# Set-up of edge visits in blocks of 128, inside the program of the layers

### Which function is being tuned?

```python
def layer(h_in, p):
    Wl, asl, adl, Wel, ael, bl, gl, bel = p
    h = h_in @ Wl
    a = (h @ asl)[src_f] + (h @ adl)[dst_f] + ea_f @ (Wel @ ael)
    a = jnp.where(a > 0, a, 0.2 * a)
    m = jax.ops.segment_max(a, dst_f, num_segments=n)
    ea = jnp.exp(a - m[dst_f])
    denom = jax.ops.segment_sum(ea, dst_f, num_segments=n)
    alpha = ea / denom[dst_f]
    out = jax.ops.segment_sum(h[src_f] * alpha[:, None], dst_f, num_segments=n) + bl
    mu = jnp.mean(out, axis=-1, keepdims=True)
    var = jnp.var(out, axis=-1, keepdims=True)
    return (out - mu) * jax.lax.rsqrt(var + 1e-05) * gl + bel, None
h, _ = jax.lax.scan(layer, x, (W, att_src, att_dst, W_e, att_edge, bias, ln_gamma, ln_beta))
return _layernorm(x + h)
```

### What does the change do?

Visits are set up in 13 blocks of 128, one visit to a partition on all 128, in two passes of 7 and 6 blocks. There is one program: the set-up's instructions stand inside the engines' streams of the second program, and the set-up's arrays lie in the second half of the ring. x is loaded in four parts by ScalarE's queue at the start. The order is: weights and tile starts, transform of layer 0 beside the gathers of the chunks' integers, source columns of the first pass, then masks between and beside the 20 items. `struct` is bf16. The masks' stores and the loads of the first superblocks' rows are issued between the items. The slots of the second half of the ring are given free when the masks are stored. The diff, cut to its core:

```diff
+NBK = -(-NV // P)
+NVB = NBK * P
+PASSES = [(0, 7), (7, NBK)]
+PB = 7
+X_PARTS = [(0, 4), (4, 16), (16, 32), (32, NT)]
...
-    struct = nc.dram_tensor("struct", (NV, NFIELD * P), FP32).ap()
-    rdrows = nc.dram_tensor("rdrows", (NV, P), BF16).ap()
+    struct = nc.dram_tensor("struct", (NVB, NFIELD * P), BF16).ap()
+    rdrows = nc.dram_tensor("rdrows", (NVB, P), BF16).ap()
...
-                    for hh in range(2):
-                        rows = struct[hh * HS * G:(hh + 1) * HS * G, :].rearrange("(s r) f -> r s f", r=G)
-                        sp.wait_ge(masks_made, hh + 1)
-                        for f, n in enumerate(["rf", "rb", "of", "ob", "rd"]):
-                            sp.dma_start(rows[:, :, f * P:(f + 1) * P], a[n][:, :, :]).then_inc(masks_stored, 16)
-                        sp.dma_start(rdrows[hh * HS * G:(hh + 1) * HS * G, :].rearrange("(s r) f -> r s f", r=G),
-                                     rdnar[:, :, :]).then_inc(masks_stored, 16)
...
-                    pool.wait_ge(chunks_known, 1)
-                    for hh in range(2):
-                        if hh:
-                            pool.wait_ge(half_used, 1)
-                        for s in range(HS):
-                            c = hh * HS + s
-                            nc.gpsimd.indirect_dma_start(
-                                eit[:, s, :], None, ei,
-                                bass.IndirectOffsetOnAxis(cvi[:, c:c + 1], 0)).then_inc(ints_gathered, 16)
...
-            strow = sb("strow", [G, 2, NFIELD * P])
+            strow = sb("strow", [G, 2, NFIELD * P], BF16)
...
+            arena = ring[:, G:2 * G, :].rearrange("p g c -> p (g c)")
+            eit = arena[:, 0:NBK * EIW].bitcast(INT32).rearrange("p (b e) -> p b e", e=EIW)
...
+                    def store_masks(p):
+                        b0, b1 = PASSES[p]
+                        sp.wait_ge(z["masks_made"], p + 1)
+                        sp.dma_start(rdrows[b0 * P:b1 * P, :].rearrange("(b r) e -> r b e", r=P),
+                                     fields[:, 0:b1 - b0, S_RD, :]).then_inc(z["masks_stored"], 16)
+                        sp.dma_start(struct[b0 * P:b1 * P, :].rearrange("(b r) f -> r b f", r=P),
+                                     fields[:, 0:b1 - b0, :, :].rearrange("p b f e -> p b (f e)"))\
+                            .then_inc(z["masks_stored"], 16)
...
-                    sp.dma_start(num, x.rearrange("(t p) d -> p t d", p=P)).then_inc(s["x_loaded"], 16)
-                    load_rows(0, 0, False)
-                    load_rows(1, 1, False)
-                    load_rd(0, 0, 0, None)
...
                     store_table(0)
+                    sp.wait_ge(z["row_made"], 1)
+                    sp.dma_start(packed[0, :].rearrange("(s w) -> s w", w=2 * NWORD),
+                                 pvi[:, :, :].rearrange("s q w -> s (q w)")).then_inc(z["row_stored"], 16)
+                    sp.wait_ge(z["row_stored"], 16)
+                    sp.dma_start(ntile[:, :], packed).then_inc(z["row_back"], 16)
+                    sp.wait_ge(z["t_cleared"], 32)
                     for k, (j, tile) in enumerate(PRE):
                         sp.wait_ge(s["ea_turned"], 2 * j + 2)
                         nxt = PRE[k + 2][1] if k + 2 < len(PRE) else AHEAD + k + 2 - len(PRE)
                         load_ea(j + 2, j % 2, nxt)
                         if k:
                             store_t(j - 1, (j - 1) % 2, PRE[k - 1][1])
+                        if k == EXTRA + 1:
+                            store_masks(0)
+                        if k == EXTRA + 1 + AHEAD // 2:
+                            store_masks(1)
+                            sp.wait_ge(z["ends_made"], 1)
+                            for f in range(2):
+                                sp.dma_start(perv[f, :].rearrange("(b r) -> b r", r=P), pv2[:, f, :])\
+                                    .then_inc(z["ends_stored"], 16)
+                            sp.wait_ge(z["ends_stored"], 32)
+                            sp.wait_ge(z["masks_stored"], 64)
+                            load_rows(0, 0, False)
+                            load_rows(1, 1, False)
+                            load_rd(0, 0, 0, None)
+                            sp.wait_ge(s["rd_spread"], 16)
+                            load_rd(1, 0, 1, None)
...
+                    pool.wait_ge(z["chunks_known"], 1)
+                    for i, (b0, b1) in enumerate(PASSES):
+                        for b in range(b0, b1):
+                            p.indirect_dma_start(eit[:, b, :], None, ei, bass.IndirectOffsetOnAxis(cvb[:, b:b + 1], 0))\
+                                .then_inc(ints_gathered[i], 16)
...
+                            if isinstance(l, int) and j == 0:
+                                pe.wait_ge(z["wx_made"], 1)
+                            if isinstance(l, int) and j == 2:
+                                pe.wait_ge(z["chunks_known"], 1)
...
                     transform(0)
+                    nbs = [b1 - b0 for b0, b1 in PASSES]
+                    pe.wait_ge(z["src_cast"], 1)
+                    turn_blocks(tmp, 0, nbs[0]).then_inc(z["src_turned"], 1)
+                    pe.wait_ge(z["tile_rows"], 1)
+                    t.transpose(banks[2][0:NSB, 0:G], nv2[:, :], ident[0:G, 0:G]).then_inc(z["tiles_turned"], 1)
...
                     for j in range(EXTRA + 1):
                         turn_item(j, j % 2, j // 2 + 1)
-                    with pe.Fori(0, AHEAD // 2) as i:
-                        for k in range(2):
-                            j = item_of_tile(0) + k
-                            turn_item(j + 2 * i, j % 2, j // 2 + 1 + i)
+                    pe.wait_ge(z["rd_made"], 1)
+                    turn_blocks(rdf, 2, nbs[0]).then_inc(z["rd_turned"], 1)
+                    pe.wait_ge(z["src_cast"], 2)
+                    turn_blocks(tmp, 0, nbs[1]).then_inc(z["src_turned"], 1)
+                    ahead(0, AHEAD // 4)
+                    pe.wait_ge(z["rd_made"], 2)
+                    turn_blocks(rdf, 2, nbs[1]).then_inc(z["rd_turned"], 1)
+                    pe.wait_ge(z["carry_found"], 1)
+                    for b in range(NBK):
+                        last = t.matmul(banks[4][:, 0:NSB], cb[:, b:b + 1].broadcast_to([P, P]), sel[:, b, :],
+                                        start=b == 0, stop=b == NBK - 1)
+                    last.then_inc(z["carry_spread"], 1)
...
+                    pe.wait_ge(z["w_scaled"], L - 1)
+                    for l in range(1, L):
+                        t.matmul(banks[1][:, (l - 1) * WXW:l * WXW], mean_of[:, :], wg[:, l - 1, :], start=True, stop=True)
+                        last = t.matmul(banks[3][:, (l - 1) * WXW:l * WXW],
+                                        gb[:, l - 1, 1:2].broadcast_to([P, P]), wx[:, l, :], start=True, stop=True)
+                    last.then_inc(z["w_means"], 1)
+                    ahead(AHEAD // 4, AHEAD // 2)
...
+                    pe.wait_ge(z["row_back"], 16)
                     first_d(0)
...
+                    for i, (t0, t1) in enumerate(X_PARTS):
+                        act.dma_start(num[:, t0:t1, :], x[t0 * P:t1 * P, :].rearrange("(t p) d -> p t d", p=P))\
+                            .then_inc(x_loaded[i], 16)
...
-                    dve.sem_inc(s["slots_free"], 4)
+                    dve.sem_inc(s["slots_free"], 2)
...
+                    link(v.tensor_copy(nrow[:, :], banks[7][:, 0:NT + 1]))
+                    link(v.tensor_tensor(cmp, vid[:, :].unsqueeze(2).broadcast_to([P, NBK, NT]),
+                                         nrow[:, 1:NT + 1].unsqueeze(1).broadcast_to([P, NBK, NT]), ALU.is_ge))
+                    link(v.tensor_reduce(nv[:, :], cmp, AX.X, ALU.add))
+                    link(v.tensor_tensor(cvf[:, :], vid[:, :], nv[:, :], ALU.subtract))
+                    v.tensor_scalar(cvb[:, :], cvf[:, :], float(NCH - 1), None, ALU.min).then_inc(z["chunks_known"], 1)
...
+                    def cast_sources(i):
+                        b0, b1 = PASSES[i]
+                        dve.wait_ge(ints_gathered[i], 16 * (b1 - b0))
+                        v.tensor_copy(tmp[:, 0:b1 - b0, :], eit[:, b0:b1, P + 2:EIW]).then_inc(z["src_cast"], 1)
+
+                    def keep_columns(i, to, first, turned):
+                        b0, b1 = PASSES[i]
+                        dve.wait_ge(turned, i + 1)
+                        for b in range(b0, b1, 4):
+                            c = min(4, b1 - b) * P
+                            last = v.tensor_copy(to[:, b * P:b * P + c], banks[first + (b - b0) // 4][:, 0:c])
+                        return last
...
+                    def masks(i):
+                        b0, b1 = PASSES[i]
+                        nb = b1 - b0
+                        dst = eit[:, b0:b1, 1:P + 1]
+                        ok, low, rel = valid[:, 0:nb, :], tmp[:, 0:nb, :], rdf[:, 0:nb, :]
+                        dve.wait_ge(z["src_turned"], i + 1)
+                        if i:
```

(157 more changed lines are left out.)

282 lines of the change are left out of this document (72 added, 210 removed).

### Where does the old version spend its time?

How to read it: one execution, slowest core, us unless ns; L and a number is a source line. 1 busy time by engine, 2 the same in 40 slices (tenths; PEclk the granted TensorE clock), 3 DMA queues, 4 the chain that set the end, 5 groups by cost and what they waited for, 6 DMA issues and landing times. The chain is left out here.

```text
span 6731.6 us, 140063 instructions
## 1 busy us (share of the span) xinstructions
PE 4057.3 (60%) x20674; PEld 3429.7 (51%) x20675; DVE 3596.0 (53%) x13772; ACT 1924.4 (29%) x6096; POOL 4673.8 (69%) x4908
## 2 busy tenths in 40 slices
PE   0678778777766536656556656553556565556562
PEld 0677677777666424444444444442444444444442
DVE  5145555545555545555555555564555555555557
ACT  0234434434333213222223222231223222222223
POOL 2377777777777637777777777736777777777771
PEclk9767766767775565555555555555555555555555
DMA  1544444444443222222322232312222323222321
GB/s 53 142 141 139 143 132 135 145 129 144 142 135 108 73 60 82 81 86 81 87 81 82 81 87 81 87 49 84 81 82 81 87 81 87 81 82 81 87 81 54
DMA packets 295993, 644.39 MB, mean 96 GB/s; under 512 B 122677, under 2 KB 163531, under 8 KB 295675
## 3 DMA queue, kind: packets, MB, share of 16 engines
q0 software_dynamic: 163488, 326.43, 19.5%
q1 hardware_dynamic: 130599, 312.69, 13.5%
q10 hardware_dynamic: 1588, 2.40, 0.1%
HBM read 616.26 MB, written 24.82 MB: 95 GB/s over the span
## 5 line engine op out<-in xcount | busy, mean ns | idle before, releaser
L662 POOL DMA_INDIRECT ring<-table,ixs x4836 | 4588.7, 949 | 1864.9 <-issue 1861.8
L827 PE MATMUL bank<-ring,hot 128*128 x9672 | 2584.4, 434 | 510.1 <-DVE hot L1249 225.8
L827 PEld LDWEIGHTS bank<-ring,hot 128*128 128x128 f32 x9672 | 2106.7, 306 | 746.4 <-issue 740.0
L1244 DVE TENSOR_TENSOR nodes<-nodes,bank 128x134 f32 x4836 | 1424.9, 295 | 1322.6 <-PE bank L827 907.2
L967 ACT ACTIVATE ring<-ring,wcol x4836 | 1456.9, 389 | 138.4 <-DVE ring L1218 133.1
L1249 DVE TENSOR_SCALAR hot<-iota_row,rdcol 128x128 f32<-128x128 f32 x4836 | 1372.2, 303 | 71.2 <-issue 36.2
L956 ACT ACTIVATE wrow<-diff 62x128 f32<-62x128 f32 x78 | 24.1, 309 | 3461.1 <-DVE diff L1206 3461.1
L772 PE MATMUL bank<-dsplit,hot_t 128*128 x4836 | 708.7, 183 | 353.0 <-issue 101.7
L772 PEld LDWEIGHTS bank<-dsplit,hot_t 128*128 128x128 bf16 x4836 | 531.2, 115 | 644.2 <-issue 569.6
L785 PE MATMUL bank<-ident,scol 128*62 128x128 f32 x78 | 30.6, 393 | 1053.4 <-DVE scol L1168 1053.4
L1096 DVE TENSOR_SCALAR hot_t<-rdall,iota_col 128x512 bf16 x1248 | 469.4, 377 | 169.4 <-PE bank L772 130.7
(11 more groups left out here) (175 smaller groups left out, 1467.0 us busy)
## 6 DMA issues: line engine op xcount, KB each, us to landing
rdall<-rdrows SPq DMA_DIRECT2D x158, 992.0 KB
ea<-in_edge_attr SPq DMA_DIRECT2D x197, 512.0 KB
ring<-table,ixs POOLq DMA_INDIRECT x4836
strow<-struct SPq DMA_DIRECT2D x80, 155.0 KB
table<-hbuf SPq DMA_DIRECT2D x36, 260.0 KB, 3.0
tirow<-tirows SPq DMA_DIRECT2D x54, 93.0 KB
tnat<-tcol SPq DMA_DIRECT2D x195, 12.0 KB
out<-nodes SPq DMA_DIRECT2D x12, 256.0 KB
```

The lines of the kernel that those rows point to most:

```text
L662: p.indirect_dma_start(ring[:, h * G + k, 0:ROW], None, table, bass.IndirectOffsetOnAxis(ixs[:, h, k:k + 1], 0))\
L827: t.matmul(visit_sum(u), hot[:, u % 8, :], ring[:, bass.ds(h * G + q * HG + u, 1), :], start=True, stop=True)\
L1244: v.tensor_tensor(own, own, visit_sum(u), ALU.add)\
```

### How long did it take before?

| | before |
|---|---|
| time, median of 3 runs | 6735.04 us (6731.28 to 6742.12) |
| the profiled execution: its time, its span | 6733.39 us, 6731.6 us |
| mean granted TensorE clock | 0.573 of full |
| TensorE matmul busy | 4057.3 us (60%) |
| VectorE busy | 3596.0 us (53%) |
| ScalarE busy | 1924.4 us (29%) |
| GpSimd busy | 4673.8 us (69%) |

### What happened to the run time?

The kernel now needs 2.8% less time.

| | before | after |
|---|---|---|
| time, median of 4 runs | 6733.16 us | 6548.85 us (6539.37 to 6551.71) |
| ratio of the times | | 0.9722, 95% interval 0.9705 to 0.9739 |
| the profiled execution: its time, its span | 6733.39, 6731.6 us | 6549.25, 6547.5 us |
| mean granted TensorE clock | 0.573 | 0.542 |

The kernel is 184.3 us faster by the medians and 184.1 us shorter in the profiled spans. First, three lines of the page of the changed kernel: its span, its busy times, and the costliest group, which answers to the earlier trace rows.

The account below looks back on a forecast made before the run. The prediction took GpSimd's queue of table gathers to set the pace, with the third superblock waiting for slots. Its sum was 6735 - 178, plus a few us for contention: 6560 us, 6525 to 6605 in 8 cases of 10.

Parts of the forecast that it names:

- The end moves with the start of the gathers, less any gap.: GpSimd's queue: the kernel's end moves with the start of the table gathers, less any gap that opens between them.
- 1.27 us for one gather: GpSimd's queue: a table gather is busy for 949 ns and takes about 1.27 us with the issue time behind it.
- First gather at about 62 us.: Set-up: 50 us from x's load kept, about 12 us allowed for weights, tile starts, shared queues; first gather 200 us earlier.
- The chain to the third superblock grows by 22 us, which later superblocks can't win back.: Layer 0: threaded mask work, transposes, stores and loads add about 22 us; third superblock starts about 178 us earlier.
- Mask work on VectorE is hidden.: Set-up: mask work runs on DVE, idle for 93 us in this stretch, and is hidden.
- Plus a few us for contention: Whole kernel: a few us added to 6735 - 178, giving 6560 us.
- the 242 us forecast: Third superblock: the chain ends near 62 + 157.5 + 22 = 242 us, while GpSimd wants the slots at 220.
- The way to end slower: Steady gathers: bf16 masks or layout add 50 ns on each of 4,836, 242 us, about 6800 us; chance of slower 0.03.

### Why was the prediction right, and where its terms were off?

**The main cause.** The whole kernel waits, in the end, for GpSimd to issue 4,836 table gathers of 949 ns at about 1.25 us from start to start. Before the change the first of them started at 262.71 us, because the set-up stood ahead of it, and now it starts at 53.01. The kernel became 184.3 us faster.

The forecast laid the earlier start to the new order, which puts x, the weights and the table first. The order is only part of it. With the new form of the set-up (128 visits at a time, bf16 masks, one program, x loaded at the start) but the old order (set-up first, then transform), the kernel took 6589.9 us and the first gather came at 121.14 us: that is 149 us of the gain by the medians and 148.5 by the profiled spans. The order on top of it gave the rest: 41 us by the medians, 35.6 by the spans (the runs of the kernel before beside the two had medians of 6738.7 and 6733.2 us, so the spans are what adds up, to 184.1). The new order with the old form was not run; as it too takes the set-up out from ahead of the gathers, how much belongs to which depends on the sequence in which they are added. One piece of the form was tried by itself: in the kernel before, with only its 62-partition stores of masks cut into 48 and 14 partitions, the time fell from 6738.7 to 6662.7 us (ratio 0.9893, 0.9863 to 0.9924), and the DMA engines' share rose from 0.14 to 0.65 while they ran. By the Trainium skill ("DMA: Bandwidth & Descriptors", section "Why a DMA increments its semaphore by 16 and not by 1"), 62 partitions leave only 2 of 16 engines at work; the share of 0.14 agrees.

**"The end moves with the start of the gathers, less any gap."** Right. The first gather moved by 209.7 us, gaps and slower gathers ahead of the third superblock took 26.1 back, and the end moved by 184.1 us in the profiled spans. The forecast's 1.27 us for one gather is not what the row of the page that it names gives: busy and idle time over the count make 1.33 us, with the pauses between layers in it. From start to start it is 1.25 us, and 1.28 with the longer gathers at every superblock's end. The sum was not hurt: 124 gathers took 158.3 us before, and the forecast used 157.5.

**"First gather at about 62 us."** It came at 53.0, 9 us earlier. From the issue of x's load to the first gather I kept 50.0 us and allowed 12 for weights and shared queues; it took 52.3. The weights did cost about 7 us: the transform began 20.8 us after x was asked for, 13.8 before. But the table's stores, which had stood behind a wait for another load and ended 5.9 us after the transform, now end 0.8 us after it.

**"The chain to the third superblock grows by 22 us, which later superblocks can't win back."** The mechanism is right and so is the sum, but the parts are not what the forecast had in mind. From the transform's end to the third superblock it took 171.9 us before and 193.1 now, 21.2 more. The part up to the first weights grew by 26.5 us (132.9 to 159.4), and the half superblock behind it was 3.6 us shorter (38.2 to 34.6) at a higher granted clock (0.70, before 0.54), which the forecast did not have. The forecast put the growth down to set-up work and transfers threaded in, but its largest piece is waiting: TensorE waited 23.2 us for edge attributes here and 9.4 before, 13.8 more. Its turns of columns, the carry and the weights' means took 12.9 us, and 2.2 us it waited for VectorE ahead of one of these turns; the rest of the stretch took 2.4 us less. The longest wait, 16.3 us, comes from SyncE, which issued no load of edge attributes from 121.4 to 140.1 us: it waited 4.1 us there for the masks' stores to land, and its two calls for `rdall` took 8.5. With these two loads of `rdall` moved behind more loads of edge attributes, the first weights came 9.4 us earlier and the third superblock 5.1 us. GpSimd waited 5.74 and 15.56 us ahead of the third superblock. Later superblocks won nothing back: the rest of layer 0 lost another 7.6 us.

**"Mask work on VectorE is hidden."** Not wholly. The passes run from 48.2 to 67.7 and from 82.7 to 99.7 us, beside gathers and items. But TensorE's 2.2 us of waiting are for a cast that stood behind the first pass, and the gathers beside the two passes took 5.3 us more in sum, up to 1.83 us each. Between the passes, with the DMA engines busier (share 0.66, beside 0.57 and 0.59), none took over 1.11 us, and with the set-up kept ahead of the transform none of the first superblock's took over 0.95. That VectorE's work is what slows them is read from this coincidence; no run changed it alone. The time did not suffer from the slow gathers, as GpSimd waited for slots behind them anyway.

**"Plus a few us for contention": 6560 us.** Measured 6548.85. The third superblock came 4.5 us earlier than the 242 us forecast, as the transform ended 4.1 us earlier than a first gather at 62 us implies. The other 4.9 of the 9 us by which the first gather was early came behind the transform, with the table's stores, and do not move the chain. The few us of contention show as 7.6 us lost in layer 0 and are balanced by 6 us won in the later layers and 2.1 us at the end. The forecast had no reason for either of these gains, so that they cancel the loss is luck. The 6 us have no shown cause: the old kernel with only its stores cut, and fp32 masks, had 3.5 us of them.

**The way to end slower**, gathers made slower by 50 ns through bf16 masks or the layout, did not happen: the mean is 949 ns in both kernels. What the forecast never asked is which part of the change brings the gain: it took everything ahead of the load of x as gone, and did not see that the stores were slow for a reason (62 partitions) that cutting each store in two removes.

### What carries over to other kernels?

When one queue of issues sets the pace of a whole kernel, measure its first issue, and then the first point at which it must wait for what it feeds; the gain of an earlier start is cut down to how far that second point moves (here 68 us of start gave 41 us by the medians). Look at the share of DMA engines while a slow transfer runs: here 0.14, near 2/16, was the sign of partitions shared out badly, and cutting the stores at partition 48 brought 70 to 76 us without hiding anything. Long calls on a DMA queue also hold back loads issued behind them, so place bulk loads where nothing behind them is urgent.

### What did the runs show of the hardware?

- A store of 62 partitions x 13 rows of 512 B held the queue for about 9.4 us; cut into 48 and 14 partitions, the two parts took about 2.4 us and up to 1.8. With half the bytes and still 62 partitions it was about 5.7 us, so neither the bytes nor the number of rows alone gives the time.
- Layer 0 can lose an earlier start again. In the run with bf16 masks alone, six waits for slots gave back 30.3 us of an earlier start of 41.6 us. The third superblock took 84.7 us there with TensorE's granted clock at 0.50; in the kernel before it took 79.6 us at 0.73, but the ninth took 79.2 us at 0.50.
- GpSimd's gathers were slower, up to 1.83 us each against a steady 0.94 us, while VectorE made masks beside them. They were not slower between the two passes, though the DMA engines' share was higher there (0.66, beside 0.57 and 0.59).
